# Cross attention: a round's maxima spread by products of a repeated column with the identity, in place of a diagonal made on GpSimd

### What does this kernel compute?

```python
# per batch and head; layer 0 splits each head into two of 8 features, so it has 32 sets of scores
q, k, v = xn @ Wq + bq, ctx @ Wk + bk, ctx @ Wv + bv
p = softmax(q @ k.T * scale)            # 64 queries x 1601 keys; layer 2 adds a mask
o = p @ v                               # layer 0: p_first - lambda * p_second
x = x + o @ Wo + bo
```

### What was edited?

GpSimd no longer multiplies the identity by the maxima, and the product of an all-ones matrix with that diagonal is gone. In its place TensorE makes four products, one for each pair: stationary is one column of `max_of` repeated 128 times, moving is the identity. The constant `ones`, the buffer `diag` and their semaphore go; VectorE's reduction of maxima waits on `spread_filled` where it waited on `diag_ready`.

```diff
-                def make_diagonal(u):
-
-                    pool.wait_ge(max_ready, u + 1)
-                    at_least(pool, spread_filled, u)
-                    full = [P, PAIRS, P]
-                    nc.gpsimd.tensor_tensor(diag[:, :, :], env.ident[:, None, :].to_broadcast(full),
-                                            max_of[:, :, None].to_broadcast(full), ALU.mult).then_inc(diag_ready, 1)
-
...
-                        if n % CUTS == 2 and round_ahead(s, n) is not None:
-                            make_diagonal(round_ahead(s, n))
...
                 def spread_max(u):
 
-                    pe.wait_ge(diag_ready, u + 1)
-                    nc.tensor.matmul(env.psum[:, SMALL, :], ones[:, :], diag[:, :, :].rearrange("p a n -> p (a n)"),
-                                     start=True, stop=True).then_inc(spread_filled, 1)
+                    pe.wait_ge(max_ready, u + 1)
+                    for pair in range(PAIRS):
+                        mm = nc.tensor.matmul(env.psum[:, SMALL, pair * P:(pair + 1) * P],
+                                              max_of[:, pair:pair + 1].to_broadcast([P, P]), env.ident[:, :],
+                                              start=True, stop=True)
+                    mm.then_inc(spread_filled, 1)
...
-                nc.vector.memset(ones[:, :], 1.0).then_inc(const_ready, 1)
+                dve.sem_inc(const_ready, 1)
...
                     dve.wait_ge(max_filled, u + 1)
-                    at_least(dve, diag_ready, u)
+                    at_least(dve, spread_filled, u)
```

More of the change, by code:

```diff
@@ L350, in cross_attention @@
     halved, maxed = env.sem("halved"), env.sem("maxed")
-    max_filled, max_ready, diag_ready = env.sem("max_filled"), env.sem("max_ready"), env.sem("diag_ready")
+    max_filled, max_ready = env.sem("max_filled"), env.sem("max_ready")
     spread_filled, spread_ready = env.sem("spread_filled"), env.sem("spread_ready")
@@ L365, in cross_attention @@
         owner_mask = sb("owner_mask", [P, subs])
-        ones = sb("ones", [P, P])
         ctx_t = sb("ctx_t", [P, 2, DC, NKEY])
@@ L373, in cross_attention @@
         max_of = sb("max_of", [P, PAIRS])
-        diag = sb("max_diagonal", [P, PAIRS, P])
         spread = sb("max_spread", [P, 2, PAIRS * P])
```

### Where does the old version spend its time?

How to read it: one execution, slowest core, us unless ns; L and a number is a source line. 1 busy time by engine, 2 the same in 40 slices (tenths; PEclk the granted TensorE clock), 3 DMA queues, 4 the chain that set the end, 5 groups by cost and what they waited for, 6 DMA issues and landing times. The chain is left out here.

```text
span 5784.7 us, 137478 instructions
## 1 busy us (share of the span) xinstructions
PE 4676.0 (81%) x60526; PEld 3286.7 (57%) x60526; DVE 4044.5 (70%) x4959; ACT 2889.8 (50%) x3122; POOL 956.9 (17%) x626
## 2 busy tenths in 40 slices
PE   7888888869889999978679999717799998313697
PEld 5555555546655666657457777517566665101397
DVE  6999999976544888863668778650288887798122
ACT  5777777751111677752236666512267775322021
POOL 2111111110000211112012111000121111465101
PEclk9999999978899999986689999859899998555798
DMA  1000000000001111100011111008411110000196
GB/s 63 13 25 24 24 24 24 13 14 18 14 34 48 47 36 36 48 11 0 15 56 48 37 37 37 8 27 292 166 45 36 38 46 11 0 0 18 53 341 232
DMA packets 84214, 297.90 MB, mean 51 GB/s; under 512 B 25008, under 2 KB 52657, under 8 KB 60113
## 3 DMA queue, kind: packets, MB, share of 16 engines
q1 hardware_dynamic: 73968, 275.18, 13.4%
q0 software_dynamic: 3072, 8.39, 0.4%
q10 hardware_dynamic: 6624, 6.03, 0.3%
HBM read 272.27 MB, written 17.30 MB: 50 GB/s over the span
## 5 line engine op out<-in xcount | busy, mean ns | idle before, releaser
L695 ACT ACTIVATE l0xscores<-l0xscores 128x1536 f32<-128x1536 f32 (+1 forms) x256 | 407.7, 1593 | 218.7 <-DVE l0xscores L757 218.4
L757 DVE TENSOR_TENSOR l0xscores<-l0xscores,l0xmax_spread 128x1536 f32<-128x1536 f32 (+1 forms) x256 | 483.4, 1889 | 20.4 <-ACT l0xmax_spread L705 19.8
L688 ACT COPY l0xscores<-psum_all 128x1536 f32<-128x1536 f32 (+1 forms) x256 | 395.0, 1543 | 68.7 <-PE psum_all L571 66.0
L766 DVE TENSOR_TENSOR l0xmax_halves<-l0xscores 128x1024 f32<-128x1024 f32 x256 | 364.2, 1423 | 6.5 <-ACT l0xscores L688 6.4
L571 PEld LDWEIGHTS psum_all<-l0xq_block,l0xk_ring 32*128 32x128 f32 x6656 | 225.8, 198 | 121.9 <-issue 121.9
L494 POOL TENSOR_TENSOR l0xmax_diagonal<-identity,l0xmax_of 128x512 f32<-128x512 f32 x64 | 158.5, 2477 | 816.0 <-DVE l0xmax_of L780 816.0
L571 PE MATMUL psum_all<-l0xq_block,l0xk_ring 32*128 32x128 f32 x6656 | 275.9, 300 | 20.7 <-issue 17.9
L2151 PE MATMUL psum_all<-x_dbl,pick 16*128 16x512 f32 x128 | 60.4, 1094 | 270.9 <-DVE pick L2200 270.9
L2185 POOL TENSOR_TENSOR y<-y,part 128x1024 f32<-128x1024 f32 x64 | 241.7, 3788 | 109.1 <-DVE part L2225 109.1
L757 DVE TENSOR_TENSOR l3xscores<-l3xscores,l3xmax_spread 128x1536 f32<-128x1536 f32 (+1 forms) x128 | 244.8, 1914 | 18.9 <-ACT l3xmax_spread L705 18.7
L757 DVE TENSOR_TENSOR l1xscores<-l1xscores,l1xmax_spread 128x1536 f32<-128x1536 f32 (+1 forms) x128 | 244.8, 1914 | 18.9 <-ACT l1xmax_spread L705 18.7
(11 more groups left out here) (473 smaller groups left out, 11268.5 us busy)
## 6 DMA issues: line engine op xcount, KB each, us to landing
l0xctx_t<-in_ctx_t SPq DMA_DIRECT2D x16, 1601.0 KB, 6.7
l1xctx_t<-in_ctx_t SPq DMA_DIRECT2D x16, 1601.0 KB, 6.8
l2xctx_t<-in_ctx_t SPq DMA_DIRECT2D x16, 1601.0 KB, 7.3
l3xctx_t<-in_ctx_t SPq DMA_DIRECT2D x16, 1601.0 KB, 6.8
w_a<-in_l2f_w SPq DMA_DIRECT2D x23, 1024.0 KB, 7.9
w<-in_l2f_w SPq DMA_DIRECT2D x23, 1024.0 KB, 5.7
w_a<-in_l3f_w1a SPq DMA_DIRECT2D x23, 1024.0 KB, 8.6
w_b<-in_l3f_w1b SPq DMA_DIRECT2D x23, 1024.0 KB, 9.8
```

The source lines that it names most:

```text
L688: nc.scalar.copy(scores[:, g // CUTS % 2, tiles_in(g), :, :].rearrange("p t i n -> p i t n"), env.psum[:, 0:PAIRS, 0:tiles_of[g % CUTS] * ...
L695: nc.scalar.activation(here, here, ACT.Exp).then_inc(exp_done, 1)
L757: nc.vector.tensor_tensor(here, here, spread[:, u % 2, None, :].to_broadcast([P, tiles, PAIRS * P]), ALU.subtract).then_inc(lowered, 1)
L766: nc.vector.tensor_tensor(halves[:, :, :], here[:, 0:2, :], here[:, 2:4, :], ALU.max).then_inc(halved, 1)
```

### What were the times without the change?

| what | value |
|---|---|
| time, median of 3 runs | 5781.52 us (5780.8 to 5789.04) |
| the profiled execution: its time / its span | 5786.53 us / 5784.7 us |
| busy over the span: PE, DVE, ACT, POOL | 4676.0, 4044.5, 2889.8, 956.9 us |
| mean granted TensorE clock, share of full | 0.887 |
| layer 0 rounds, from the first diagonal to the last | 64.6 to 1240.0 us, 64 rounds (18.7 us each) |
| layer 0, `make_diagonal` (L494, POOL) | 64 x 2477 ns |
| layer 0, idle time of DVE before L757 until ACT's copy of the spread maxima (L705) | 19.8 us in 64 rounds |
| layer 0, idle time of PE before L622 until the diagonal | 142.1 us |
| layer 1, idle time of PE before L622 until the diagonal | 7.8 us in 32 rounds |

### Did it help?

Faster: a run takes 1.5% less time than it did.

| | before | after |
|---|---|---|
| time, median of 4 runs each | 5785.28 us (5780.8 to 5794.75) | 5701.26 us (5696.03 to 5704.88) |
| ratio | | 0.9852 (0.9835 to 0.9869, 95% interval) |
| span of the profiled execution | 5784.7 us | 5693.8 us |
| busy PE / DVE / ACT / POOL | 4676.0 / 4044.5 / 2889.8 / 956.9 | 4636.5 / 3950.5 / 2867.7 / 516.3 |

The kernel is 84 us faster; 5718 us was predicted, with a range of 5685 to 5755. One of the five executions of the last experiment took 6168.65 us at a mean granted TensorE clock of 0.762, where the others took 5753.2 to 5763.3 us at 0.885 to 0.887; its median is of all five, and its ratio leaves that one out.

The account below looks back on a forecast made before the run. VectorE was taken to bound the first cross attention and TensorE the other three; 5781.5 us less 60 us in the first and 3 us in the others gave 5718 us, range 5685 to 5755.

Parts of the forecast that it names:

- 64 x 0.84 = 54 us of the bounding engine: First cross attention, VectorE's halves' maximum: without GpSimd's multiplication beside it, 1.22 instead of 2.06 us in each of 64 rounds.
- The sum for a round, 0.95 us: First cross attention: 0.84 us from the undisturbed halves' maximum plus 0.1 us of shorter idle time, 60 us in all.
- about 0.7 us there, in place of the 1.0 us lost now: First cross attention, VectorE's wait for ScalarE's copy of the spread maxima: earlier spreading shortens idle time by 0.1 us a round.
- a few us in all. I take 3 us off: Other three cross attentions: product time even, 1.10 against 1.13 us; TensorE's waits on the diagonal go, 3 us gained.
- The rival: TensorE-bound cross attentions: unhidden weight loads double a pass's time, 2.2 us a round, adding 105 us; chance of slower 0.06.

Follow-up runs that it names:

- the last experiment: The changed kernel, but TensorE starts the four products only after GpSimd's plain write of 2752 elements a partition into an unread buffer: 5757.72 us, ratio to the kernel before 0.9953.

### Why was the prediction right, and which step of it failed?

**The total held, the split of it did not.** The forecast was 5718 us, 63.5 us under the 5781.5 us from which it set out; measured were 5701.3 us against 5785.3, 84 us less. It took 60 us for layer 0, which measured 66.3 us between the first and the last spread of the maxima (1176.8 to 1110.5 us), and 3 us for the other three cross attentions, which measured 14.9.

**The step that failed: "64 x 0.84 = 54 us of the bounding engine".** The prediction read that VectorE is 95% busy in layer 0, saw that the diagonal on GpSimd stretched one VectorE instruction a round from 1.22 to 2.06 us, and booked that time as the gain. With this load alone put back, TensorE not waiting for it, the kernel took 5711.7 us, only 10 us more than the change's 5701.3, and layer 0 grew by 5.5 us. VectorE's busy time rose by 45.7 us for that instruction and its wait for the spread maxima fell by 36.8 us. A busy engine's time counts only where it is what the next step waits for. At a round's end in layer 0 the next subtraction waits for ScalarE, which copies the spread maxima after its exponential and the keys, while VectorE makes the halves' maximum beside it. As a count of where VectorE's time went the prediction's sum was close: over 200 to 1100 us VectorE was busy 851.1 us before and 856.6 after, so 17.66 and 16.78 us a round, 0.88 less, and its idle time fell from 1.0 to 0.85 us a round. That the total came out near is partly luck, because the 54 us were booked to a load that by itself costs 5.5 to 14.8 us.

**The main cause of the measured outcome is that TensorE spreads the maxima at once instead of some 2.5 us later.** With TensorE made to wait that long for a write on GpSimd that leaves VectorE undisturbed (2.39 us, halves' maximum at 1.22 us), the kernel took 5757.7 us, and layer 0 took 1162.6 us: 52.1 of its 66.3 us were lost again. VectorE then waits 65.7 us for the spread maxima in place of 39.5, and 45.1 us in place of 17.4 for the products of the values, which TensorE does behind the spreading, together 53.9 us more. The load on VectorE adds 14.8 us when it comes on top of the late start (1162.6 against 1177.4 us), 5.5 us by itself.

**The step that the prediction left out: the clock.** The profile before had a granted TensorE clock of 0.96 for 200 to 400 us, in layer 0, and no term of the sum was made of it. In the kernel after, TensorE hardly stands idle ahead of the spreading product (11.5 us in layer 0 in place of 142.1), and the clock is 1.00 in the mean from 100 to 1100 us; with the product late again it was 0.96, and with the diagonal made but not waited for it stayed at 1.00. The same round, with the same work, took 17.67 us at a clock of 1.00 and 19.31 us at 0.91 in the kernel with the late start, and 17.46 us in the kernel after. So at full clock the late start costs 0.21 us a round, an estimated 13 us, and the estimate for what goes with the lower clock is the other 39 of the 52.1 us. With a shorter hold of TensorE, until VectorE's subtraction was done, layer 0 grew by 16.5 us, 15 of them in fifteen rounds at a clock of 0.92 or 0.93, which took 18.1 us in place of 17.1. No run kept the clock up while the product was late.

**The step that was mis-sized: "about 0.7 us there, in place of the 1.0 us lost now", a gain of 0.1 us.** "There" is where VectorE waits, at a round's end, for the spread maxima. The prediction did hold that TensorE's earlier start shortens VectorE's other idle time and that ScalarE's order keeps part of it. The 0.7 us was nearly right: 39.5 us in 64 rounds, 0.62 us a round. But the 1.0 us was all of VectorE's idle time in a round, and only 19.8 us in 64 rounds, 0.31 us, were lost at that place before: the wait there doubled, as the load had been filling it. What shrank is the wait for the products of the values, from 48.8 to 17.4 us, which the prediction didn't name. The sum for a round, 0.95 us, comes out near the measured 66.3/63 = 1.05 us because before the change VectorE had both the load and the waits; its first term cannot be taken as the price of removing the load alone.

**The other three cross attentions: "a few us in all. I take 3 us off".** TensorE bounds there, and before the change it idled 7.8, 2.6 and 7.8 us ahead of the spreading product, 18.2 us in all; after it, 0.0 in each. Its busy time in these products went from 35.4 us to 35.4 and 36.3. Measured were 7.3, 1.0 and 6.6 us less. The prediction had the direction and left out the sum: of 18.2 us of waits on the engine that bounds, 14.9 came back. With the unread diagonal still made, layer 1 kept all of this gain (529.7 us for 25 rounds, as in the kernel after, against 535.5), so there, too, it is the wait and not the load.

**The rival did not happen.** By it the eight weight loads from one repeated column would not be hidden and would cost a pass twice its time, and the kernel would end at 5827 us. The eight passes took 1.16 us in the timeline, where 1.10 us was forecast and the old product took 1.13, and with the old wait kept and the new product the four cross attentions were 3.5 us longer in sum.

**What stays open.** 9.7 us of the 90.9 us between the two profiled executions lie outside the four spread spans. The stretch from layer 0's last spread to layer 1's first took 642.0 us before and 630.5 after. Over all seven kernels its length goes with its granted clock: 630.5, 633.0 and 631.4 us at 0.91, 0.91 and 0.90, and 638.6 to 644.9 us at 0.89 in the other four. Why the clock differs there, where the code is nearly all the same, is not shown. The kernel with the old wait and the new product took 5797.2 us, 10 us over the kernel before, of which the cross attentions' rounds explain 3.5. And how much of the late start's cost is the clock was estimated from rounds, not tested.

### What carries over to other kernels?

An engine that is 95% busy is not thereby the one that every round waits for: before booking a saved microsecond on it, follow the next handover and see who arrives last. Lateness has a threshold in the handover: at full clock, holding the product back until the subtraction was done cost nothing (17.46 us for the same round with and without), a hold of 2.39 us cost 0.21 us, and one until the halves' maximum was done cost 0.61 us; up to a point ScalarE is not free to take the result any earlier. But the stage grew by 16.5, 52.1 and 100 us in these three runs, and by the estimate most of each goes with a lower granted clock: so read the clock of the rounds beside their length before a loss is put down to a handover, and give a clock below 1.00 in the profile before a term of its own. And two costs that sit in the same slack, a load on one engine and a delay on another, must be tried apart, since each looks like the whole gain in the profile.

### What did the runs show of the hardware?

- GpSimd and VectorE took turns. GpSimd's product of the identity with the maxima, 512 elements a partition, took 1.04 us at its shortest, in a first round where VectorE had nothing running as it began, and 2.48 us as a rule: it was issued 0.17 us after a subtraction on VectorE had begun, and the halves' maximum behind that subtraction took 0.84 us more than usual. A plain write of 2752 elements, 2.39 us, ran beside the same two VectorE instructions and lengthened neither (1219 ns for the halves' maximum).

The rows of the tile view, the diagonal before in layer 1 and the write of the last experiment in layer 0:

```profile
L494 POOL TENSOR_TENSOR l1xmax_diagonal<-identity,l1xmax_of x32: 1041/2485/2487, 1884.4 to 2547.4; 128x512 f32<-128x512 f32 x32
```

```profile
L492 POOL MEMSET l0xwritten_only<- x64: 2391/2392/2400, 62.3 to 1224.0; 128x2752 f32 x64
```

  The Trainium skill, "SBUF — State Buffer", section "SBUF: two separate sides", says that a VectorE instruction with two SBUF inputs and a GpSimd instruction exclude each other for their whole length, and only if the GpSimd one reads SBUF; the numbers above agree with both halves of that.

- A product whose stationary side is one column repeated 128 times costs nearly what any other does: 75.0 us for 512 passes of 128 columns in layer 0, 0.146 us each, and 36.3 us for 256 in layer 3, 0.142 us each, where 128-column passes with full weights in a feed-forward part take 0.137 us (201.5 us for 1472). Its weight loads take 191 ns each in the mean in layer 0, those of the feed-forward part 198 ns.

- The granted TensorE clock of layer 0 went with TensorE's wait ahead of the spreading product: over 200 to 1100 us it was 1.00 of full speed in the kernel after (1.00 is 2.4 GHz), 0.98 with the product held back until the subtraction, 0.95 before, and 0.92 with it held back until the halves' maximum; there the 512 passes, 75.0 us in the kernel after, took 90.6 us. It was lower in short stretches at 0.50 (1.2 GHz) and not throughout: one lasted from 370.3 to 373.8 us in the run held back until the subtraction, and began 1.0 us after a product ahead of which TensorE had been idle for 2.45 us. A round with such a stretch took 19.31 us, and one with the same work and none 17.67 us, in the run with the write on GpSimd.
